# Ninth step's denominators moved among the early steps, and the last normalisation with channels on partitions

**Trace summary.** The page is one execution under the profiler, slowest core; times in us unless marked ns, Lnnn a source line. Parts: engine busy times, 40 slices in busy tenths (PEclk is TensorE's granted clock), DMA queues, the critical chain, the costliest instruction groups (busy, mean ns, idle before and its releaser), DMA issues.

```text
span 221.6 us, 4990 instructions; the slowest of 8 cores (219.8 to 221.6 us)
## 1 busy us (share of the span) xinstructions
PE 207.8 (94%) x1986; PEld 143.3 (65%) x1987; DVE 144.4 (65%) x268; ACT 137.6 (62%) x224; POOL 100.0 (45%) x140
## 2 busy tenths in 40 slices
PE   7889999899999999999999998989888999999994
PEld 3564556686889986577799877766553454545553
DVE  6682668994331148979957336467549998898743
ACT  2315668666631119899744389844769998897640
POOL 4202129998367205256711979209077909220000
PEclk9999999999999999999999999999999999999999
DMA  6959599975799000000000000340000000000000
GB/s 130 268 179 213 135 238 299 219 120 197 172 210 184 9 3 3 0 0 3 4 0 3 0 0 11 84 126 0 0 0 3 0 3 0 3 0 0 4 0 24
DMA packets 12694, 15.78 MB, mean 71 GB/s; under 512 B 864, under 2 KB 9600, under 8 KB 12288
## 3 DMA queue, kind: packets, MB, share of 16 engines
q1 hardware_dynamic: 12672, 15.46, 29.7%
HBM read 12.50 MB, written 2.97 MB: 70 GB/s over the span
## 4 chain that ended last, share of the span: by engine, by line
PE 57%; DVE 12%; DMA 11%; ACT 9%; issue 4%; POOL 3%; SPq 3%; DVEq 0%; ACTq 0%
PE ps L777 13%; PE ps L1085 7%; PE ps L767 6%; PE ps L1043 5%; DMA relative<-fbuf 4%; DMA rm<-relative 4%; DMA x_tok<-in_x 3%; ACT arena L1320 3%; PE ps L731 3%; ACT arena L1325 3%; PE ps L709 2%; PE ps L714 2%; SPq L422 2%; PE ps L745 2%; PE ps L874 2%
## 5 line engine op out<-in xcount | busy, mean ns | idle before, releaser
L1702 DVE RECIPROCAL arena<-ps 128x257 f32<-128x257 f32 x24 | 40.6, 1752 | 6.2 <-PE ps L1043 6.2
L777 PE MATMUL ps<-wvo,arena 128*128 128x128 f32 x256 | 31.8, 279 | 0.3 <-issue 0.3
L777 PEld LDWEIGHTS ps<-wvo,arena 128*128 128x128 f32 x256 | 29.7, 192 | 2.1 <-issue 1.2
L509 POOL TENSOR_TENSOR sm<-sm,mx 128x512 f32<-128x512 f32 x16 | 16.7, 1045 | 30.0 <-DVE mx L1482 29.7
L1085 PE MATMUL ps<-arena,pt 128*64 128x257 f32 x192 | 25.9, 392 | 0.0
L1495 DVE COPY arena<-ps 128x512 f32<-128x512 f32 x16 | 10.9, 689 | 21.8 <-PE ps L767 21.8
L1320 ACT ACTIVATE arena<-ps 128x771 f32<-128x771 f32 x24 | 19.5, 814 | 4.5 <-PE ps L1043 4.5
L539 POOL TENSOR_TENSOR pt<-late 128x192 f32<-128x192 f32 (+3 forms) x36 | 20.0, 590 | 2.3 <-PE ps L1085 1.7
L1325 ACT ACTIVATE arena<-arena 128x771 f32<-128x771 f32 x24 | 20.3, 848 | 0.7
L1199 ACT COPY arena<-ps 128x512 f32<-128x512 f32 x16 | 9.3, 590 | 16.5 <-PE ps L767 16.5
L1043 PE MATMUL ps<-xw,kbuf 32*128 32x257 f32 x192 | 17.2, 427 | 2.1 <-ACT arena L1320 1.4
(11 more groups left out here) (199 smaller groups left out, 369.7 us busy)
## 6 DMA issues: line engine op xcount, KB each, us to landing
rm<-relative SPq DMA_DIRECT2D x12, 256.0 KB, 5.6
xw<-normalised SPq DMA_DIRECT2D x4, 512.0 KB, 11.0
relative<-fbuf SPq DMA_DIRECT2D x6, 264.0 KB, 2.9
rest_in<-in_rest SPq DMA_DIRECT2D x1, 1545.5 KB, 16.0
band<-in_band SPq DMA_DIRECT2D x1, 1028.0 KB, 9.3
xw<-rotated SPq DMA_DIRECT2D x8, 128.5 KB, 3.1
rm<-relative SPq DMA_DIRECT2D x8, 128.0 KB, 3.3
arena<-in_value SPq DMA_DIRECT2D x1, 1024.0 KB, 10.9
```

Of the source, the lines that this page charges most:

```text
L509: g.tensor_tensor(sm[:, n % 2], sm[:, n % 2], over_window, ALU.subtract).then_inc(sub_done, 1)
L777: mm = t.matmul(ps[:, Y_BANKS[c * 2 + k // 2], (k % 2) * P:(k % 2 + 1) * P], zh[:, h, k * P:(k + 1) * P], wvo[:, h, :], start=(h == 0), st ...
L1702: d.reciprocal(r_buf[:, s % BLK, ACT_ROWS, :], ps[:, divisor_bank(s), 0:NQ]).then_inc(r_dve, 1)
```

**Timings so far.**

- time, three runs: 223.65 us median (223.47 to 227.26)
- the profiled execution's own time: 223.43 us
- its span, slowest core: 221.6 us (the eight cores: 219.8 to 221.6)
- granted TensorE clock: 1.000 on every core
- TensorE matmul / weight load busy: 207.8 us (94%) / 143.3 us (65%)
- VectorE busy: 144.4 us (65%)
- ScalarE busy: 137.6 us (62%)
- GpSimd busy: 100.0 us (45%)
- VectorE reciprocal of the late loop (L1702), x24: mean 1752 ns
- ScalarE logarithm / inverse of the late loop (L1320, L1325), x24 each: mean 814 / 848 ns

**Reference program.**

```
x = x + attn_a(layernorm(x))      # 16 heads of 64, band of +-16 tokens, relative keys
x = x + ffn(layernorm(x))
x = x + attn_b(layernorm(x))
x = x + ffn(layernorm(x))

attn_b: qkv = x @ w_qkv + b_qkv, 16 heads of 8; q, k = elu(q) + 1, elu(k) + 1
        weights = (rope(q) . rope(k)) / (q . k)      # one division for each head and pair of tokens
        out = (weights @ v) @ w_out + b_out

ffn:    x_prev = x one token back, zeros ahead of the first token
        xr = mu_r * x + (1 - mu_r) * x_prev;   xk = mu_k * x + (1 - mu_k) * x_prev
        out = sigmoid(xr @ W_r.T) * (square(relu(xk @ W_k.T)) @ W_v.T)

layernorm(x) = (x - mean) / sqrt(var + 1e-5)         # over the 128 channels
```

**Modification.**

- The denominators of a ninth step, (quad 1, block 3), are made among the early ones; its place in the late loop keeps only its products with the features (`z`). Slots and banks of the late loop are counted over the 23 steps that are left (`NTH`).
- The early denominators and early sums stand at other places in the lists of TensorE and ScalarE; in the late loop the third denominators come ahead of the first sums, and the second ahead of the residual.
- GpSimd waits for the third unit's output before it rotates the second unit's keys; two fills of zeros are gone.
- The mix of the feed-forward's two inputs is back + mu * (now - back): one subtraction, and one fused instruction for each, where it was a product and a fused instruction for each.
- The last normalisation leaves channels on partitions. TensorE makes the centred sum from weights less their mean over the channels (`centre_weights`, on VectorE earlier), ScalarE squares it, a product with ones gives the variance on all partitions, then ln and exp on ScalarE and one product on VectorE. The residual of the end is made in a bank of its own, copied, and turned by two transposes that stand between the key and the gate products. The products that keep TensorE busy in the end go from 8 + 2 to 1.

Cut to its core (left out: the declarations, and the counts `NTH[s]` in place of `s` in `log`, `inverse` and `den`):

```diff
@@ -66,14 +66,18 @@
 QUERY_BANK = 2
-EARLY = [(1, 0), (1, 1), (1, 2), (0, 0), (0, 1), (0, 2), (0, 3), (0, 4)]
+EARLY = [(1, 0), (1, 1), (1, 2), (0, 0), (0, 1), (0, 2), (0, 3), (0, 4), (1, 3)]
 EARLY_KEPT = 6
+EARLY_SUMS = 8
...
 QUAD_ENDS = [s for s, (q, kb) in enumerate(LATE) if kb == BLK - 1]
-WARM_END = (2, 7, 2)
+WARM_END = 1
...
 STEPS_B = len(LATE)
+TAKEN = {LATE.index(step): i for i, step in enumerate(EARLY) if step in LATE}
+DIVIDED = [s for s in range(STEPS_B) if s not in TAKEN]
+NTH = {s: j for j, s in enumerate(DIVIDED)}
...
@@ -272,7 +276,7 @@
         r_buf = arena[:].rearrange("p (k h t) -> p k h t", k=BLK, h=ROWG)
-        r_early = lambda i: r_kept[:, i] if i < EARLY_KEPT else r_buf[:, i]
+        r_early = lambda i: r_kept[:, i] if i < EARLY_KEPT else r_buf[:, i - 2]
...
@@ -296,8 +300,11 @@
-        xh4, k4, e4, s4 = (fbuf[:, k * FW:k * FW + QSEL * E].rearrange("p (k e) -> p k e", e=E) for k in range(1, 5))
-        x4 = ps[:, 7, 0:QSEL * E].rearrange("p (k e) -> p k e", e=E)
+        k4, e4, s4 = (fbuf[:, k * FW:k * FW + QSEL * E].rearrange("p (k e) -> p k e", e=E) for k in range(2, 5))
+        centre = band[:, 0:E]
+        wout_c = band[:, E:3 * E].rearrange("p (k e) -> p k e", e=E)
+        wout_mean = band[:, 3 * E:3 * E + 2]
+        square, spread, raw = (band[:, 4 * E + k * 3 * E:4 * E + (k + 1) * 3 * E] for k in range(3))
...
@@ -387,9 +396,8 @@
         ACT_BANK, DVE_BANKS, Z_BANKS, OUT_BANK = 2, (1, 0), (5, 6), 7
-        FIRST_END = 2
-        divisor_bank = lambda s: DVE_BANKS[s % 2]
-        TURN_END, KEY_END, GATE_END, VALUE_END = 5, 6, 0, 1
+        divisor_bank = lambda j: DVE_BANKS[j % 2]
+        CENTRE_END, SUM_END, VALUE_END, RAW_END, IDLE_END, KEY_END, GATE_END = 0, 2, 3, 4, 5, 6, 1
...
@@ -615,10 +623,8 @@
             mask_queries(3)
-            g.wait_ge(f_kps, 2)
-            g.memset(o_t[:, 0:P - 1], 0.0).then_inc(cleared, 1)
-            g.memset(g_pad[:, :, 0:P - 1], 0.0).then_inc(cleared, 1)
             own_rows()
+            g.wait_ge(f_out, 3)
...
@@ -1001,13 +1007,12 @@
             value(1)
-            values_out(c, 3, range(NP_, NP_ + 4))
+            values_out(c, 3, range(NP_, H))
+            early_z(0)
             early_den(5)
-            values_out(c, 3, range(NP_ + 4, H))
-            early_z(0)
+            early_z(1)
...
             turn_mid(1)
-            early_z(1)
...
@@ -1015,21 +1020,22 @@
             value(2)
+            early_den(6)
...
             early_z(4)
-            early_den(6)
+            early_den(7)
+            turn_mid(2)
+            early_den(8)
+            project(2)
             early_z(5)
-            turn_mid(2)
-            early_den(7)
-            project(2)
+            turn_keys(2)
             early_z(6)
-            turn_keys(2)
...
                 quad, jb = LATE[s]
-                need(t, ln_done, s)
-                need(t, r_dve, s - 1)
+                need(t, ln_done, NTH[s])
+                need(t, r_dve, NTH[s] - 1)
...
@@ -1055,17 +1061,22 @@
                 t.wait_ge(o_ev, 1)
-                t.wait_ge(cleared, CLEARED + 2)
-                for k in range(QSEL):
-                    t.matmul(x4[:, k, :], o_t[:, k * P:(k + 1) * P], ident[:], start=(k == 0), stop=False)
+                t.wait_ge(centred, 4)
+                t.wait_ge(r_dve, len(DIVIDED) - 1)
+                t.matmul(ps[:, CENTRE_END, 0:NQ], centre, o_t[:, P - 1:], start=True, stop=False)
...
-                for p in range(NP_ - 2, NP_):
-                    t.wait_ge(g_last, p - NP_ + 3)
-                    for k in range(QSEL):
-                        mm = t.matmul(x4[:, k, :], g_pad[:, p % 2, k * P:(k + 1) * P], wout[:, p, :], start=False, stop=(p == NP_ - 1 and k == QSEL - 1))
+                for k in range(2):
+                    t.wait_ge(g_last, k + 1)
+                    mm = t.matmul(ps[:, CENTRE_END, 0:NQ], wout_c[:, k, :], g_sb[:, k, :], start=False, stop=(k == 1))
                 mm.then_inc(x4_ps, 1)
+                t.matmul(ps[:, OUT_BANK, 0:NQ], ident[:], o_t[:, P - 1:], start=True, stop=False)
+                t.wait_ge(squared, 1)
+                t.matmul(ps[:, SUM_END, 0:NQ], ones[:], square[:, 0:NQ], start=True, stop=True).then_inc(sum_ps, 1)
+                t.matmul(ps[:, OUT_BANK, 0:NQ], wout[:, NP_ - 2, :], g_sb[:, 0, :], start=False, stop=False)
+                t.matmul(ps[:, OUT_BANK, 0:NQ], wout[:, NP_ - 1, :], g_sb[:, 1, :], start=False, stop=True).then_inc(raw_ps, 1)
+                stay_warm(idle_late, WARM_END, IDLE_END)
...
@@ -1073,8 +1084,13 @@
                     join_output()
-                t.wait_ge(r_act, s + 1)
-                t.wait_ge(r_dve, s + 1)
+                if s in TAKEN:
+                    t.wait_ge(e_inv, TAKEN[s] + 1)
+                    weights = r_early(TAKEN[s])
+                else:
+                    t.wait_ge(r_act, NTH[s] + 1)
+                    t.wait_ge(r_dve, NTH[s] + 1)
+                    weights = r_buf[:, NTH[s] % BLK]
...
@@ -1094,33 +1110,29 @@
             den(0)
-            early_z(7)
+            early_z(EARLY_SUMS - 1)
+            den(1)
             own_residual()
-            den(1)
+            den(2)
             for s in range(STEPS_B):
-                if s and s + 1 < STEPS_B - 1:
-                    if s == 1:
-                        den(2)
-                    den(s + 2)
                 z(s)
+                if s + 3 in NTH:
+                    den(s + 3)
...
-            stay_warm(idle_late, WARM_END[0] + WARM_END[1], VALUE_END)
-            for k in range(QSEL):
-                t.wait_ge(f_xh, BLK + k + 1)
-                mm = t.transpose(ps[:, TURN_END if k else FIRST_END, k * P:(k + 1) * P], xh4[:, k, :], ident[:])
-                if k != 1:
-                    mm.then_inc(f_tps, 1)
-            stay_warm(idle_late, WARM_END[2], VALUE_END)
-            t.wait_ge(f_tev, LAST + 1)
...
             for back in range(2):
+                t.wait_ge(f_tev, LAST + back)
...
             mm.then_inc(f_kps, 1)
+            t.wait_ge(raw_ev, 1)
+            for k in range(OWN // P):
+                mm = t.transpose(ps[:, RAW_END, k * P:(k + 1) * P], raw[:, k * P:(k + 1) * P], ident[:])
+            mm.then_inc(raw_turned, 1)
...
@@ -1350,25 +1362,27 @@
             early_inverse(4)
-            early_log(5)
...
             rstd_of(2, FIRST_NORM, f_mv, f_ln, f_rstd)
-            early_inverse(5)
+            early_log(5)
...
             turned(2)
+            early_inverse(5)
...
             sigmoid(2)
+            early_log(6)
+            early_inverse(6)
             rstd_of(2, UNITS, b_mv, b_ln, b_rstd)
-            early_log(6)
+            early_log(7)
             turned_mid(2)
-            early_log(7)
-            early_inverse(6)
+            early_inverse(7)
+            early_log(8)
             exp_neg(2)
-            early_inverse(7)
+            early_inverse(8)
             keep_keys(2)
-            for s in range(STEPS_B):
+            for s in DIVIDED:
...
@@ -1378,15 +1392,13 @@
                     a.copy(o_t[:, P - 1:], ps[:, OUT_BANK, 0:NQ]).then_inc(o_ev, 1)
-            a.wait_ge(f_mv, LAST)
-            a.activation(lnv[:, 0:QSEL], mv[:, 0:QSEL, 1], ACT.Ln, bias=eps[:, 0:1]).then_inc(f_ln, 1)
-            a.wait_ge(f_ln, LAST)
-            a.activation(rstd[:, 0:QSEL], lnv[:, 0:QSEL], ACT.Exp, scale=-0.5).then_inc(f_rstd, 1)
+            a.wait_ge(x4_ps, 1)
+            a.activation(square[:, 0:NQ], ps[:, CENTRE_END, 0:NQ], ACT.Square).then_inc(squared, 1)
+            a.wait_ge(sum_ps, 1)
+            a.activation(spread[:, 0:NQ], ps[:, SUM_END, 0:NQ], ACT.Ln, bias=eps[:, 0:1], scale=1.0 / E).then_inc(ln_end, 1)
+            a.wait_ge(ln_end, 1)
+            a.activation(spread[:, 0:NQ], spread[:, 0:NQ], ACT.Exp, scale=-0.5).then_inc(spread_done, 1)
             a.preload_act_table_set("sigmoid_and_others")
-            a.wait_ge(f_tps, LAST)
-            a.activation(fx4[:, P - 1:P], ps[:, FIRST_END, P - 1:P], ACT.Copy, scale=R["has_prev"]).then_inc(f_tev, 1)
-            a.wait_ge(f_tps, LAST + 1)
-            a.copy(fx4[:, P:], ps[:, TURN_END, P:QSEL * P]).then_inc(f_tev, 1)
...
@@ -1553,10 +1565,11 @@
                 need(d, f_kps, u)
+                step = blocks(f_prev[:, 0, 0:n * P])
+                d.tensor_tensor(step, now, back, ALU.subtract).then_inc(f_prevd, 1)
+                d.wait_ge(f_prevd, u + 1)
                 for k in range(2):
-                    d.tensor_scalar(blocks(f_prev[:, k, 0:n * P]), back, mu_rest[:, k:k + 1], None, ALU.mult).then_inc(f_prevd, 1)
-                    d.wait_ge(f_prevd, 2 * u + k + 1)
-                    d.scalar_tensor_tensor(blocks(f_mix[:, k, 0:n * P]), now, R["mu"][:, k:k + 1], blocks(f_prev[:, k, 0:n * P]),
+                    d.scalar_tensor_tensor(blocks(f_mix[:, k, 0:n * P]), step, R["mu"][:, k:k + 1], back,
...
@@ -1572,6 +1585,17 @@
+            def centre_weights():
...
+                d.wait_ge(q_ps, NC * NP_)
```

(53 more changed lines are left out.)

**Outcome.** The edit saved 1.5% of the run time.

The changed kernel takes 221.02 us (median of 20 runs) beside 224.1 us (20 runs) of the kernel before: ratio 0.9848, 95% interval 0.9831 to 0.9865, so 3.4 us or 1.5% faster (0.0152 x 224.1). Three of the 20 runs after (223.67, 224.51 and 244.12 us) fell in a slower state of the chip, which the ratio leaves out. The forecast was 219.6 us, in a range of 218.0 to 221.5.

The account below looks back on a forecast made before the run. Three engines share one pace: ScalarE sets it early in the late loop, TensorE is full from 174 us. Savings of 1.6 + 0.8 + 1.8 = 4.2 us, taken as 4.0, gave 219.6 us, range 218.0 to 221.5.

Parts of the forecast that it names:

- the late loop: Work up to 174.69 us, where steps bound by TensorE begin: 1.6 us saved, first denominators' 0.4 us delay included.
- the part ahead of it: Before the late loop: cheaper mixing and a later GpSimd start save time; TensorE's own work caps it at 0.8 us.
- The new end: After the last outputs: shorter products, joined output and normalisation, less 0.3 us for transposes ahead of the gate; net 1.8 us.
- The single subtraction in the feed-forward's mix: Ahead of the late loop: one subtraction for two multiplications can remove TensorE's 0.56 us wait at 137.21.
- GpSimd's later start: Ahead of the late loop: features wait for VectorE's third gate, so two slowed VectorE operations get back about 0.6 us.
- the ninth step: Its divisions leave the late loop, its sums stay: 0.65 us of TensorE and 1.66 us of ScalarE removed there.
- the new order of the first denominators: Start of the late loop: second denominators ahead of the residual shorten ScalarE's 0.84 us wait at 166.13.
- the early sums that hold up the first denominators: Ahead of the late loop: sums now behind the turned keys delay the first denominators by about 0.4 us.
- The cap of 0.8 us for TensorE's own work: Ahead of the late loop: TensorE's own work lets only 0.8 us of the savings there arrive.
- The four-row logarithm and inverse: Early, on ScalarE: about 1.05 us each, fitting into its 2.57 us gap ahead of the normalisation at 155.95.
- The other side: Strongest way to a slower kernel: late GpSimd features and held-up keys start the loop 4 us later, 225 us; slower 0.03.
- The longer early row of ScalarE: Ahead of the late loop: it holds up the keys, part of the feared 4 us later loop start.

**Why the prediction was nearly right, and which of its terms were off.**

The forecast of 219.6 us was 1.4 us too low: the gain was put at 4.0 us (a sum of 4.2) and is 3.4 by the ratio of the times, 3.3 by the stretches of the traces. 0.6 us of the 1.4 is gain that was missing; the rest is that the kernel before took 223.65 us in the three runs that the forecast started from and 224.1 us in 20, and that the two medians of 20 differ by 3.1 us where the ratio makes it 3.4. The direction held, because three things came off a path that is one chain, each without calling up a new wait of its own size. That the sum came near has luck in it: the late loop was put 1.4 us too high (2.0 against 0.59), the part ahead of it 0.7 us too low (0.8 - 0.4 against 1.13).

- **Main cause.** The new end is worth 1.57 us: with the old end put back alone the two last stretches took 1.57 us longer together, as in the kernel before, and no other stretch moved (ratio of the times 0.9929 instead of 0.9848, which is 1.8 us with an uncertainty of some 0.7). The single subtraction in the feed-forward's mix is worth 0.87 us: with the old mix alone, the stretch from the second unit's turn to the late loop went from 28.72 to 29.59 us. The late loop is 0.6 us shorter. Another 0.26 us ahead of the loop come from GpSimd's later start (0.15 us, measured by taking its wait away) and from what else the new early order does (the rest, by subtraction; no run shows it alone).
- **The step that failed: the late loop.** I added up the work of TensorE and ScalarE from the first late denominators and took the ninth step out of both. That gave 2.0 us by the denominators of the seventh late step (1.6 us, with the first ones 0.4 us late); the traces show 0.93 us there and 0.59 at the loop's end. I had left GpSimd's row out of the sum. Its features for the second late sums were ready at 168.7 us in the kernel before and were taken at 169.30, a slack of 0.6 us, and in the changed kernel they came 0.3 us sooner after the first late denominators. So these sums could come forward by 0.9 us and no more. In the changed kernel TensorE waits 0.5 us for them, the next denominators stand behind that wait, and ScalarE, whose row I had shortened by 1.66 us, is idle for 1.57 us. When the features were signalled block by block, this wait went and the loop took 44.45 us instead of 44.90. From 0.93 to 0.59 us the gain shrank at one place: the change has put denominators ahead of the products with the output weights, and TensorE waits there for ScalarE (0.26 us), where the kernel before had no wait. No run puts this order back, so that price is read and not tested. The two waits are not the whole shortfall: with the features split, the seventh step's denominators came 1.38 us forward, still not 2.0, and where the rest went is open.
- **Two means, one slack.** Both the ninth step and the new order of the first denominators were booked as gains. With the ninth step put back, the loop took 44.95 us; with the old order, 44.89; with both changes, 44.90; in the kernel before, which has neither, 45.49. They do not add up: each alone brings the second late sums to where their features are just ready, 5.55 to 5.61 us behind the first late denominators. The ninth step has its 0.5 us only with the features split (44.45 beside 44.95).
- **Ahead of the loop: under-sized.** I allowed 0.8 us, less 0.4 us for the early sums that hold up the first denominators, and the stretch gained 1.13. The cap of 0.8 us for TensorE's own work did not hold. The mix counted for 0.87 us, not 0.56: VectorE's row for it went from 3.04 to 2.17 us, and the idle time that I read in front of one product of TensorE was only one part of that. GpSimd's later start was put at 0.6 us; it gives 0.15, although the two VectorE operations each get back what I read (0.95 to 0.56 and 0.81 to 0.56 us): a part of it is hidden behind ScalarE, and 0.25 us go to GpSimd's work beside the normalisation's scalings, which now take 1.11 us instead of 0.86. The four-row logarithm and inverse did not quite fit into ScalarE's gap: the normalisation's statistics are finished 1.99 us sooner, its logarithm starts only 1.60 us sooner, as the inverse stands ahead of it. The early sums hold the first late denominators up: these start 0.43 us behind the copy of the keys where they started 0.14 behind, so 0.3 us and not 0.4.
- **The end: nearly right.** Net 1.8 us forecast, 1.57 measured. The last outputs took 1.14 us and not 1.06, the join 0.63 and not 0.53. The logarithm and exponential over 257 columns took 0.49 and 0.43 us, and the product of one column added 0.14, so that from the last output to the key products 2.80 us pass and not 2.4. The two transposes ahead of the gate, put at 0.3 us, cost nothing: from the start of the key products to the last addition it is 3.36 us after and 3.38 before.
- **The other side.** A late GpSimd was named as the way to 225 us. The wait for it exists, but it comes from the third unit's keys, not from the held-back start: when GpSimd no longer waited for the third unit's output, TensorE's stall stayed at 0.51 us. The longer early row of ScalarE did hold up the normalisation ahead of the keys, by 0.4 us, where 4 us had been feared.

**What to carry to other kernels.**

When a step is taken out of a balanced loop, follow every engine's row to the first point where the loop would get ahead of it, the idle-looking producer as well: its slack, here 0.6 us between features ready and features used, and what the producer itself is brought forward, here 0.3 us, cap all gains in front of it together, and changes that use the same slack must not be summed. Compare stretches between marks on one core rather than spans: here cores differ by 2 us in their spans and by a few hundredths in their stretches, which prices each part of a large change. A wait that the change creates may be cheap to split: signalling the first half of a producer's output gave back 0.45 us.

**What the runs showed of the hardware that was not expected.**

With the ninth step's denominators taken out of the gap between the transposes and the projection of the third unit, TensorE's granted clock fell to 0.50 (1.2 GHz) on five cores of eight in one profile and on three in another, behind gaps of 0.86 and 0.57 us with a row of transposes of 0.84 us between. The twelve products there took 2.93 us instead of 1.61, and the late loop started 1.00 us later on these cores. With the denominators in the gap, no core of any of the six profiles lost that time in this stretch. So 0.65 us of work that saves next to nothing in the loop can still keep the clock up. The gaps alone do not decide it: on core 0 of the first of the two profiles the same two gaps, 0.87 and 0.57 us, left the clock of the twelve products at its upper level (1.61 us), and what tells the cores apart is open. The Trainium skill, page "TensorE: Matmul & The Clock Gate", section "What's actually happening", says that the array's lower rate is the default and that activity lifts it; the levels here agree.

VectorE's three scalings of the third unit's normalisation, with one operand from SBUF, took 1.11 us beside GpSimd's work and 0.86 us without. Holding GpSimd back until the third unit's output freed a square and an addition (0.39 and 0.25 us) and slowed these by 0.25.
